# Expert outputs scattered to token order in the expert loop instead of gathered in the attention stage

**Profile.** One profiled execution on the slowest core, in us unless ns is written; L12 is line 12 of the kernel. 1 busy time (PEld: TensorE's weight loads), 2 busy tenths in 40 slices (PEclk: granted clock), 3 DMA queues, 4 the chain that ended last, 5 costly groups with the idle time before them and its releaser, 6 DMA issues. The chain is left out here.

```text
span 744.5 us, 12551 instructions
## 1 busy us (share of the span) xinstructions
PE 649.2 (87%) x3480; PEld 440.3 (59%) x3481; DVE 447.5 (60%) x1331; ACT 267.6 (36%) x597; POOL 332.8 (45%) x418
## 2 busy tenths in 40 slices
PE   5999798782899999999999999999979459689685
PEld 4744465551577777777777777777754225344333
DVE  6599687773377767777777777777421342343431
ACT  2332365552122222222222222222238256648360
POOL 1033599996333333333333333333307664746550
PEclk9999899997799999999999999999999689979796
DMA  7574379886733526243444435223429986733230
GB/s 240 167 152 105 114 229 263 262 261 187 220 107 92 180 91 176 97 149 121 131 142 116 154 109 164 92 93 91 108 73 248 258 209 173 215 108 113 80 105 28
DMA packets 79497, 112.16 MB, mean 151 GB/s; under 512 B 12023, under 2 KB 66263, under 8 KB 76727
## 3 DMA queue, kind: packets, MB, share of 16 engines
q1 hardware_dynamic: 66559, 80.09, 36.7%
q0 software_dynamic: 10704, 29.24, 14.3%
q10 hardware_dynamic: 2176, 2.10, 0.8%
HBM read 79.77 MB, written 31.52 MB: 149 GB/s over the span
## 5 line engine op out<-in xcount | busy, mean ns | idle before, releaser
L897 POOL DMA_INDIRECT xg<-xn_dram,slot_token x127 | 120.2, 947 | 240.3 <-PE bank L909 230.3
L917 PE MATMUL bank<-w_gu,exT 128*128 x508 | 174.1, 465 | 0.0
L933 PE MATMUL bank<-w_dn,ehT 88*128 x508 | 131.1, 380 | 1.3 <-ACT ehT L982 1.1
L1036 DVE CUSTOM_DVE_ANT_0 junk<-bank,mask 128x512 bf16<-128x512 f32 (+3 forms) x256 | 117.5, 483 | 0.0
L933 PEld LDWEIGHTS bank<-w_dn,ehT 88*128 88x128 f32 x508 | 93.9, 189 | 31.8 <-issue 11.8
L917 PEld LDWEIGHTS bank<-w_gu,exT 128*128 128x128 f32 x508 | 92.7, 192 | 30.3 <-issue 1.2
L1173 POOL DMA_INDIRECT gath<-slots_y_dram,cidx x96 | 93.2, 971 | 28.7 <-issue 24.4
L987 ACT ACTIVATE esilu<-bank 128x176 f32<-128x176 f32 x127 | 40.3, 317 | 175.4 <-PE bank L917 175.4
L982 ACT ACTIVATE ehT<-bank 88x256 f32<-88x256 f32 x127 | 48.1, 379 | 111.7 <-PE bank L926 111.7
L1014 DVE TENSOR_TENSOR eh<-bank,esilu 128x176 f32<-128x176 f32 x127 | 43.4, 342 | 66.5 <-ACT esilu L987 65.8
L1287 ACT ACTIVATE pt<-bank 128x512 f32<-128x512 f32 x128 | 70.8, 624 | 22.3 <-PE bank L1208 10.9
(11 more groups left out here) (146 smaller groups left out, 851.9 us busy)
## 6 DMA issues: line engine op xcount, KB each, us to landing
slots_y_dram<-ey SPq DMA_DIRECT2D x127, 128.0 KB, 1.7
front<-qk_parts_dram SPq DMA_DIRECT2D x120, 128.0 KB, 3.1
qk_parts_dram<-front SPq DMA_DIRECT2D x24, 256.0 KB, 2.7
w_dn<-in_down_w_dram SPq DMA_DIRECT2D x4, 1408.0 KB
w_gu<-in_gate_w_dram SPq DMA_DIRECT2D x16, 352.0 KB, 3.9
w_gu<-in_up_w_dram SPq DMA_DIRECT2D x16, 352.0 KB, 4.3
q_second<-qk_parts_dram SPq DMA_DIRECT2D x24, 128.0 KB
k_second<-qk_parts_dram SPq DMA_DIRECT2D x24, 128.0 KB
```

Source lines behind the costliest of these rows:

```text
L897: pool.indirect_dma_start(out=xg[:, j % XB, :], out_offset=None, in_=shared.xn_dram, in_offset=bass.IndirectOffsetOnAxis(ap=slot_token[:, ...
L917: mm = pe.matmul(psGU[b][:, 0:2 * M].rearrange("p (g m) -> p g m", g=2), xT[:, b, k, :], w_gu[:, :, bass.ds(e, 1), k, :].rearrange("p g e ...
L933: mm = pe.matmul(psY[:, 0:D], hT[:, j % 2, k, :], w_dn[:, bass.ds(e, 1), k, :].rearrange("p e n -> p (e n)"), start=(k == 0), stop=(k == 1))
L1036: ins = dve.tensor_tensor_reduce(junk[:, n % 3, i * w:(i + 1) * w], bk[:, i * w:(i + 1) * w], mask[:, SEQ - w:SEQ], 1.0, NEG, ALU.add, ALU ...
```

**Timings so far.**

- median of three runs: 747.34 us
- profiled execution, its own time: 746.26 us
- its span in the profile: 744.5 us
- TensorE busy in the span: 649.2 us (87%)
- VectorE busy: 447.5 us (60%)
- ScalarE busy: 267.6 us (36%)
- GpSimd busy: 332.8 us (45%)
- expert loop, first gather's tile to the last tile: about 194 to 556 us
- window 300 to 400 us (expert loop): TensorE, VectorE, GpSimd busy: 99.96, 73.37, 33.37 us; granted clock 1.00
- window 100 to 164 us (dense stage): TensorE, VectorE, GpSimd busy; DMA share: 53.56, 48.01, 61.71 us; 0.86
- attention stage, to the end of the span: about 556 to 744.5 us

**Computes.**

```python
def block(x, ...):                       # x: 4 x 512 tokens of 256, float32
    xn = layernorm(x)
    return x + attention(xn) + ffn(xn)   # attention: 16 heads of 16, RoPE, causal

def ffn(xn):                             # 32 experts of width 176, 6 for each token
    scores = sigmoid(xn @ w_router)
    topk_idx = top 6 of scores + corr_bias, within the best 4 of 8 groups
    topk_w = scores[topk_idx]            # weights without the bias
    eo[e] = (silu(xn @ gate_w[e]) * (xn @ up_w[e])) @ down_w[e]
    shared = (silu(xn @ sh_gate) * (xn @ sh_up)) @ sh_down
    return sum over the 6 experts of topk_w * eo + shared
```

**Change tried.** The route stage writes, beside each xn row, the token's 32 scores and, for each expert, the row of the output to which that pair goes (6 x token + j); xn_dram rows grow from 256 to 320 numbers, and 128 padding rows are added. The expert loop scales by the score as it forms h, picks the output row of each slot into idx, and scatters y to token_y with an indirect DMA from GpSimd, in place of SyncE's direct store. The attention stage loads eight rows for each token (six expert rows, the shared expert's, and x) with direct DMAs and sums them with one reduction. The addition of x leaves the dense stage.

```diff
# route stage
-            for j in range(TOPK):
-                ins = dve.tensor_tensor(wide[:, j], onehot[:, j], scores[:], ALU.mult)
-            link(dve.tensor_reduce(topw[:].rearrange("p t j -> p j t"), wide, AX.X, ALU.add))
...
+            sp.dma_start(shared.xn_dram[0:T, D:D + 2 * E].rearrange("(t p) e -> p t e", p=P), extra[:]).then_inc(rows_stored, 16)
+            sp.dma_start(shared.xn_dram[T:T + P, :], pad).then_inc(rows_stored, 16)
...
+            for j in range(1, TOPK):
+                ins = dve.scalar_tensor_tensor(out=row_of, in0=onehot[:, j], scalar=float(j),
+                                               in1=repeat(token6[:].unsqueeze(2), 2, E) if j == 1 else row_of,
+                                               op0=ALU.mult, op1=ALU.add)
...
# dense stage, GpSimd
-                pool.tensor_tensor(yout[:, b, :], yout[:, b, :], xres[:, b, :], ALU.add).then_inc(y_summed, 1)
# expert loop
-    XB = 3
+    XB, YB = 3, 3
...
-            def store(j, b):
-                sp.wait_ge(y_copied, j + 1)
-                sp.dma_start(shared.slots_y[j * P:(j + 1) * P, :], y[:, b, :]).then_inc(y_stored[b], 16)
...
             def gather(j):
-                wait(pool, xt_done, j - XB + 1)
+                wait(pool, idx_ready, j - XB + 1)
...
-            for j in range(N):
-                gather(j)
+            def scatter(j):
+                pool.wait_ge(y_copied, j + 1)
+                if j >= 1:
+                    pool.wait_ge(y_stored[(j - 1) % YB], 16 * ((j - 1) // YB + 1))
+                pool.indirect_dma_start(out=shared.token_y, out_offset=bass.IndirectOffsetOnAxis(ap=idx[:, j % YB:j % YB + 1], axis=0),
+                                        in_=y[:, j % YB, :], in_offset=None).then_inc(y_stored[j % YB], 16)
+
+            gather(0)
+            for s in range(N + 4):
+                if s + 1 < N:
+                    gather(s + 1)
+                if s >= 4:
+                    scatter(s - 4)
...
-            def gated(j):
+            def gated(j, e):
...
-                dve.tensor_tensor(h[:, b, :], psGU[b][:, M:2 * M], silu[:, b, :], ALU.mult).then_inc(h_ready, 1)
+                dve.scalar_tensor_tensor(out=h[:, b, :], in0=psGU[b][:, M:2 * M],
+                                         scalar=xg[:, j % XB, D:D + E][:, bass.ds(e, 1)], in1=silu[:, b, :],
+                                         op0=ALU.mult, op1=ALU.mult).then_inc(h_ready, 1)
+                wait(dve, y_stored[j % YB], 16 * (j // YB))
+                dve.tensor_copy(idx[:, j % YB:j % YB + 1], xg[:, j % XB, D + E:D + 2 * E][:, bass.ds(e, 1)]).then_inc(idx_ready, 1)
 
             def copy_y(j):
                 dve.wait_ge(y_done, j + 1)
-                wait(dve, y_stored[j % 2], 16 * (j // 2))
-                dve.tensor_copy(y[:, j % 2, :], psY[:, 0:D]).then_inc(y_copied, 1)
+                dve.tensor_copy(y[:, j % YB, :], psY[:, 0:D]).then_inc(y_copied, 1)
# attention stage
+            def load_rows(t):
+                wait(sp, combined, t - RB + 1)
+                own, dst = slice(t * P, (t + 1) * P), rows[:, t % RB]
+                sp.dma_start(dst[:, 0:TOPK].rearrange("p j n -> p (j n)"),
+                             shared.token_y[TOPK * t * P:TOPK * (t + 1) * P, :].rearrange("(p j) n -> p (j n)", j=TOPK)).then_inc(rows_in[t % RB], 16)
+                sp.dma_start(dst[:, TOPK], shared.shared_y[own, :]).then_inc(rows_in[t % RB], 16)
+                sp.dma_start(dst[:, TOPK + 1], A["x"][own, :]).then_inc(rows_in[t % RB], 16)
...
-                for j in range(TOPK):
-                    pool.indirect_dma_start(out=gath[:, b, j, :], out_offset=None, in_=shared.slots_y,
-                                            in_offset=bass.IndirectOffsetOnAxis(ap=idx[:, b, j:j + 1], axis=0)).then_inc(gathered[b], 16)
...
-                ins = dve.scalar_tensor_tensor(out=a, in0=gath[:, t % 2, j, :], scalar=topw[:, t, j:j + 1],
-                                               in1=base[:, t % 2, :] if j == 0 else a, op0=ALU.mult, op1=ALU.add)
+                dve.tensor_reduce(acc[:, t % (2 * TPB), :].unsqueeze(2), rows[:, t % RB].rearrange("p j n -> p n j"), AX.X,
+                                  ALU.add).then_inc(combined, 1)
```

More of the change, by code:

```diff
@@ L148, in ffn_attention_program @@
     shared.A, shared.out = A, out
-    shared.xn_dram = dram("xn_dram", [T, D])
-    shared.slots_y = dram("slots_y_dram", [SLOT_TILES * P, D])
+    shared.xn_dram = dram("xn_dram", [T + P, D + 2 * E])
+    shared.token_y = dram("token_y_dram", [TOPK * T + P, D])
     shared.shared_y = dram("shared_y_dram", [T, D])
@@ L165, in ffn_attention_program @@
         shared.ident = constant(shared, "ident")
-        shared.topw = sb(whole, "topw", [P, NT, TOPK])
-        shared.slot = sb(whole, "slot", [P, NT, TOPK], U32)
         shared.front = sb(whole, "front", [P, HEADS * SEQ])
@@ L179, in ffn_attention_program @@
             shared.slot_token = sb(ffn, "slot_token", [P, P], U32)
-            shared.place = sb(ffn, "place", [P, 2, NT, TOPK], F16)
-            shared.token = sb(ffn, "token_number", [P, NT])
-            shared.row16 = sb(ffn, "row16", [P, P], F16)
+            shared.spare_row = sb(ffn, "spare_row", [P, 2])
             shared.xT_all = shared.w_gu[:, 0, E - NT:E].rearrange("p e k m -> p e (k m)")
@@ L190, in ffn_attention_program @@
             with ExitStack() as dense:
+                shared.place = sb(dense, "place", [P, 2, NT, TOPK], F16)
+                shared.token = sb(dense, "token_number", [P, NT])
+                shared.row16 = sb(dense, "row16", [P, P], F16)
                 shared.ws_gu = sb(dense, "ws_gu", [P, 2, KD, MS])
@@ L200, in route_block @@
 def route_block(nc, shared):
-    A, bank, ident, topw, slot = shared.A, shared.bank, shared.ident, shared.topw, shared.slot
+    A, bank, ident = shared.A, shared.bank, shared.ident
     w_gu, w_dn, ws_gu, ws_dn, w_qkv = shared.w_gu, shared.w_dn, shared.ws_gu, shared.ws_dn, shared.w_qkv
@@ L225, in route_block @@
         xT_all, hT_all = shared.xT_all, shared.hT_all
-        scores = front([P, NT, E])
+        extra = front([P, NT, 2 * E])
+        scores, row_of = extra[:, :, 0:E], extra[:, :, E:2 * E]
         sfc = front([P, NT, E])
@@ L231, in route_block @@
         tmpb = spare[:, NT * GROUPS * GROUPS:2 * NT * GROUPS * GROUPS]
+        pad = tmpb[:, E:E + D + 2 * E]
         wide = w_gu[:, 0, 0:NT].rearrange("p e k m -> p (e k m)")[:, 0:TOPK * NT * E].rearrange("p (j t e) -> p j t e", j=TOPK, t=NT)
@@ L247, in route_block @@
         slotf = front([P, NT, TOPK])
+        slot = front([P, NT, TOPK], U32)
+        token6 = front([P, NT])
         own = sb("own", [P, 1])
@@ L266, in route_block @@
         own_turned = sem("own_turned")
+        rows_ready, rows_stored = sem("rows_ready"), sem("rows_stored")
         block = ctx.enter_context(nc.Block())
@@ L287, in _ @@
             sp.wait_ge(xn_ready, NT)
-            sp.dma_start(shared.xn_dram.rearrange("(t p) n -> p t n", p=P), x[:]).then_inc(xn_stored, 16)
+            sp.dma_start(shared.xn_dram[0:T, 0:D].rearrange("(t p) n -> p t n", p=P), x[:]).then_inc(xn_stored, 16)
             sp.wait_ge(xn_stored, 16)
@@ L291, in _ @@
                 sp.dma_start(w_dn[:, e:e + 8], A["down_w"][e:e + 8].rearrange("e (p k) n -> p e k n", k=2)).then_inc(shared.down_in, 16)
+            sp.wait_ge(rows_ready, 3)
+            sp.dma_start(shared.xn_dram[0:T, D:D + 2 * E].rearrange("(t p) e -> p t e", p=P), extra[:]).then_inc(rows_stored, 16)
+            sp.dma_start(shared.xn_dram[T:T + P, :], pad).then_inc(rows_stored, 16)
             sp.wait_ge(shared.dense_in, 16 * (3 + HC))
+            sp.wait_ge(rows_stored, 32)
         @block.gpsimd
@@ L321, in _ @@
             act.wait_ge(logits_done, PAIRS)
-            nc.scalar.activation(scores[:], bank[2][:].rearrange("p (t e) -> p t e", e=E), ACT.Sigmoid).then_inc(sig_done, 1)
+            nc.scalar.activation(scores, bank[2][:].rearrange("p (t e) -> p t e", e=E), ACT.Sigmoid).then_inc(sig_done, 1)
             for u, (g, c, rows) in enumerate(UNITS):
@@ L417, in _ @@
             dve.tensor_copy(shared.row16[:], constant(shared, "row"))
-            dve.tensor_scalar(shared.token[:], constant(shared, "steps"), constant(shared, "tile"), None, ALU.add)
+            dve.tensor_scalar(shared.token[:], constant(shared, "steps"), constant(shared, "tile"), 1.0, ALU.add, ALU.add)
+            dve.tensor_scalar(shared.spare_row[:, 0:1], constant(shared, "tile"), float(T + 1), None, ALU.add)
+            dve.tensor_scalar(shared.spare_row[:, 1:2], constant(shared, "tile"), float(TOPK * T), None, ALU.add)
             dve.wait_ge(sig_done, 1)
-            link(dve.tensor_tensor(sfc[:], scores[:], repeat(bias[:].unsqueeze(1), 1, NT), ALU.add))
+            link(dve.tensor_tensor(sfc[:], scores, repeat(bias[:].unsqueeze(1), 1, NT), ALU.add))
             pairs = sfc[:].rearrange("p t (g a b) -> p (t g) a b", a=2, b=2)
@@ L510, in _ @@
```

(111 more changed lines are left out.)

4 lines of the change are left out of this document (removed).

**Effect.** Change in run time: +24.0%.

The changed kernel takes 925.61 us (median of four runs, 923.54 to 928.11); the kernel before, measured beside it, takes 746.99 us. The ratio is 1.2397, with a 95% interval of 1.2345 to 1.2448: 24% slower. The profiled execution has a span of 922.0 us where it was 744.5.

The account below looks back on a forecast made before the run. TensorE was taken to bound the expert loop, GpSimd the attention stage; a new expert-loop cycle would leave TensorE idle. 747 + 160 (loop) - 30 (attention) - 12 (dense) = 865, put at 862 us, range 810 to 910.

Parts of the forecast that it names:

- The other stages, forecast as 12 and 30 us of gain: Dense stage gains 12 of a possible 19 us without the addition; attention stage gains 30 without gathers; route stage about level.
- The attention stage at 158 us: Attention stage: some 145 us of TensorE work in 188 us; with gathers off its path, about 158 us.
- The period of 4.17 us: Expert loop: one gather and one whole scatter in series per tile, 1.25 + 2.72 + 0.2 = 4.17 us.
- The loop's loss of 160 us: Expert loop: the new cycle lengthens each tile's period from about 2.88 to 4.17 us, 160 us more.
- 1.28 x 125 = 160: Expert loop: 1.28 us more a tile, times 125, gives the 160 us of loss.
- the old period as 2.88 us: Expert loop before the change: about 2.88 us a tile, from 362 us over 127 tiles.
- Waiting for x, h or y is hidden: Expert loop: TensorE idles under the longer period, so waiting for x, h or y adds nothing.
- The other side, 739 us: Expert loop: scatter lands in 1.7 us, period 3.15, loss only 34 us; faster by over 0.2% had chance 0.07.

**Why the prediction was right in its mechanism and too low in its size.**

The prediction was 862 us, with a range of 810 to 910; the kernel took 925.6 us, against 747.0 before. The direction and the mechanism hold. The time lies outside the range.

**Main cause.** The kernel is slower because the expert loop waits in series once a tile: VectorE copies the scatter indices of a tile only when the scatter of three tiles earlier has landed, GpSimd's next gather waits for that copy, and the next scatter stands behind that gather in GpSimd's program. In the trace that is 0.43 + 1.27 + 2.55 us a tile, median 4.26 us and mean 4.49 us, where a tile took 2.81 us before. Five index columns instead of three take the wait away and give 124 us back (801.6 us); four buffers for the gathered rows instead of three take the gather out of it and give 110 us (815.4 us). With both, and the scatters going in turn to two tensors so that none waits for the last one's landing, the kernel takes 737.0 us with the same number of indirect DMAs; its attention stage loads other data of the same size, so that only its time counts. With a direct store in place of the scatter, and four buffers for the gathered rows, it takes 710.7 us. So 189 of the 215 us by which the changed kernel stands above that went with the waits, and 26 us are left with the scatter, in which some scatters still waited, 16 us in all. In the expert stage alone it is 190 of 211 us.

**The other stages, forecast as 12 and 30 us of gain: right.** The forecast gave the dense stage 12 us and the attention stage 30 us, and the route stage nothing. The dense stage gave 14 us, the route stage took 1 us more, and from the first attention matmul on it was 28 us less. The direct store with four gather buffers shows the two in the total: 710.7 us against 745.3. That the dense stage's gain comes from the removed addition of x on GpSimd was argued; GpSimd was busy there for 80.7 us where it was 90.2, but no run puts the addition back alone.

**The attention stage at 158 us: near, by other sums.** It takes 160.5 us. TensorE has 134 us of work there. The first rows arrived 25 us after the stage's first matmul, their loads standing behind 24 loads of q and k on the same queue, so that VectorE sat idle for 34 us before its first reduction; and one reduction takes 3.74 us where six additions took 2.9. With TensorE busy for 134 of the 160.5 us, most of both was hidden.

**The period of 4.17 us, from one gather at 1.25 us, one landing of 2.72 us and 0.2 us for the rest: right as the typical turn.** It is 4.26 us. From the scatter's issue to the index copy it takes 2.55 us, of which 2.43 to the landing, and from the index copy to the gather 0.43 us, so two errors cancel. The Trainium skill, "DMA: Bandwidth & Descriptors", section "Anatomy of one DMA — SWDGE (gpsimd) path", puts the fixed cost of a DMA issued by GpSimd near 2.0 us and most of it in the receipt of the last write. By its fit a scatter of 128 KB would take 2.3 us, an estimate; the trace has 2.4 us from issue to landing as median, and 4.6 as the longest.

**The loop's loss of 160 us: the term that failed.** It measured 218. This is the step "1.28 x 125 = 160", and these things were wrong in it:

- It took the typical turn for the mean. 30 of 126 turns are over 4.5 us, and the mean is 4.49 us: 0.23 x 126 = 29 us, the largest part. It is the landing that is late. Of 127 scatters 27 took over 2.6 us to land, each beside loads on SyncE's queue or beside packets of the DMA queues that the profile calls instruction; of the 88 with neither beside them none did. Before the change VectorE never sat idle for a store, though some stores landed 4.2 us after their issue, so the same lateness cost nothing. That the other traffic causes the late landings is read from their falling together; no run takes that traffic away.
- It took the old period as 2.88 us, and called it 362 us over 127 tiles, which is 2.85. Between gathers it was 2.81 us, the first at 184 us and not at 194: 0.07 x 126 = 9 us.
- The turn itself is 4.26 instead of 4.17 us: 11 us. And 4.17 - 2.88 is 1.29, times 126 turns instead of 125: 2.5 us.
- It left out the drain, the last tiles' way through the pipeline. From the last gather to the attention stage it takes 25.1 us where it took 18.6: 6.5 us.

Together these are 58 us, the difference between 160 and 218.

**"Waiting for x, h or y is hidden": right only behind the longer wait.** With the scatter taken out altogether the loop still took 3.36 us a tile and the kernel 772.8 us; with a fourth gather buffer it took 2.86 us and 710.7 us. The gather had been released by the transposes of a tile; now the index copy, some steps later, releases it, and three buffers are one too few. A third wait, of each scatter for the last one's landing, held the loop at 3.20 us when both others were gone (796.0 us); with the scatters in turn to two tensors, each waiting for the last but one, it was 2.89 us. The prediction had found one of these cycles: the longest.

**The other side, 739 us if a scatter lands as fast as a direct store (1.7 us):** no scatter did; the fastest took 2.4 us.

**What to carry to other kernels.**

When a change puts a DMA's landing in front of a buffer that every tile needs, follow that buffer's release round the loop through each engine's program order and add up the turn; one buffer more for the gathered rows was worth 110 us here, two more index columns 124 us. Then look for the next cycle, since the two fixes together gave only 130 us until a third wait was gone. Use the mean of a landing in a loop with other traffic and not the typical one: once a landing is in the cycle every late one is paid in full. And sort the late ones by what else the DMA queues moved, the instruction queues included.

**What the runs showed of the hardware.**

- A reduction of 128x2048 float32 over an innermost stride of 1 KB takes VectorE 3.74 us, 1.83 ns for each element that it reads; a multiply-add of 128x256 takes 0.485 us, 1.9 ns for each element that it writes. Six of the latter take 2.9 us. The reduction sums eight rows; the same eight rows summed by seven multiply-adds would take 3.4 us, an estimate from the 0.485 us, so the single instruction is the slower way here.
- GpSimd starts an indirect DMA 0.28 us after the end of VectorE's index copy that releases it, and 0.30 us after its own last one. After the landing of the scatter for which it waits it starts the next one 0.78 us later, and VectorE its copy 0.13 us later.
- A scatter of 128 rows of 1 KB takes GpSimd 0.99 us to issue and lands 2.4 us after its issue began, at the latest 4.6 us in the changed kernel. With no other traffic between issue and landing all 88 such scatters landed within 2.45 us; of 25 beside instruction packets alone 15 took over 2.6 us, up to 3.6.
